# A RWKV, attention and mixture-of-experts block: the final gather-and-add stage moved into the last body of the recurrence

### Which function is being tuned?

```python
xn = _layernorm(x)
x = x + L1_attn(xn) + L1_ffn(xn)      # L1_attn: the recurrence
...
# inside L1_ffn: every token takes two rows of exp_out, weighted by its gates
exp_out = jnp.einsum('ecf,efd->ecd', hmid, W2) + b2[:, None, :]
gate = gates[t_flat, e_flat] * kp.astype(flat.dtype)
p_g = jnp.minimum(p_eff, capacity - 1)
moe = jnp.zeros((N, d), flat.dtype).at[t_flat].add(exp_out[e_flat, p_g] * gate[:, None])
return x + moe.reshape(Bb, Tt, d)
```

### What was edited?

`combine` is gone. In the last body of the recurrence GpSimd issues the gathers (sets of buffers in the tiles `chn` and `w1`, which nothing else uses any more in this body; three sets of one group), VectorE does the additions at given ticks of the two periods and the rest behind them, and the sync engine loads the sums, stores the results and loads the next sums into four buffers. Groups 14 and 15, whose sums are made in this body, are added to in `x1` and stored to the output from there. The order of the groups is 0, 1, 2, 3, 4, 14, 5 to 13, 15.

```diff
@@ -1041,7 +1041,12 @@
     return places
 
 
-def recurrence(pr, io, c):
+TAIL_SETS = 3
+TAIL_ORDER = [0, 1, 2, 3, 4, N // GT - 2, *range(5, N // GT - 2), N // GT - 1]
+TAIL_TICKS = ({5: 0, 9: 1, 13: 2, 17: 3, 21: 4}, {1: 5, 4: 6, 8: 7, 12: 8, 16: 9, 20: 10})
+
+
+def recurrence(pr, io, c, slot, gate):
 
     nc = pr.nc
     NCH = GT // CH
@@ -1085,6 +1090,13 @@
         ex, ey = sb("ex", [P, EU, D]), sb("ey", [P, EU, D])
         ext, eht = sb("ext", [P, DC, ET]), sb("eht", [P, 4, ET])
         places = expert_places()
+        gathered = [ctx.enter_context(nc.semaphore(f"gathered{i}")) for i in range(TAIL_SETS)]
+        flat_chn = chn[:, :, :, :].rearrange("p i c (a n) -> p i (c a) n", n=D)
+        flat_w1 = w1[:, :, :].rearrange("p c (a n) -> p c a n", n=D)
+        tail_y = [[flat_chn[:, 0, :, :], flat_chn[:, 1, :, :]], [flat_chn[:, 2, :, :], flat_chn[:, 3, :, :]], [flat_w1[:, 0, :, :], flat_w1[:, 1, :, :]]]
+        tail_base = [flat_chn[:, 4, :, :], w2[:, 0:G, :], w2[:, G:2 * G, :], eht[:, :, :]]
+        NB = len(tail_base)
+        based = [i for i, n in enumerate(TAIL_ORDER) if n < NG - 2]
 
         def halves(ap, n):
 
@@ -1168,7 +1180,7 @@
                         for q in range(1 - e, QN, 2):
                             dve.memset(pair[e][CH * q:CH * (q + 1), :], 0)
 
-        def two_periods(n_, front, middle, back, ahead, e, more):
+        def two_periods(n_, front, middle, back, ahead, e, more, last=False):
 
             fronts = [None if not front[k] else sum(front[:k]) for k in range(2)]
             middles = [None if not middle[k] else sum(middle[:k]) for k in range(2)]
@@ -1181,6 +1193,18 @@
             with pr.body() as (block, s):
                 @block.sync
                 def _(sp):
+                    def load_base(j):
+
+                        sp.dma_start(tail_base[j % NB], rows(io["s_sum"], TAIL_ORDER[based[j]], GT)).then_inc(s(f"base_here{j % NB}"), 16)
+
+                    def store_sum(j):
+
+                        sp.wait_ge(s("combined"), G * (based[j] + 1))
+                        sp.dma_start(rows(io["out"], TAIL_ORDER[based[j]], GT), tail_base[j % NB]).then_inc(s(f"sum_stored{j % NB}"), 16)
+                        if j and j + 3 < len(based):
+                            sp.wait_ge(s(f"sum_stored{(j - 1) % NB}"), 16 * ((j - 1) // NB + 1))
+                            load_base(j + 3)
+
                     if e is not None:
                         sp.dma_start(ex[:, :, :], rows(io["s_ei"], e * EG, ET)).then_inc(s("ex_here"), 16)
                     if middle[1]:
@@ -1190,6 +1214,9 @@
                         if z is not None:
                             sp.dma_start(tok[:, :, :].rearrange("p g n -> p (g n)"), io["s_tok"][bass.ds((n_ + k - 2) * P, P), :]).then_inc(s("tok_here"), 16)
                             sp.dma_start(x1[:, :, :], rows(io["s_base"], n_ + k - 2, GT)).then_inc(s("x1_here"), 16)
+                        if last and k == 0:
+                            for j in range(NB):
+                                load_base(j)
                         for tick in range(TICKS):
                             if x is not None and tick == RT_TICK + 1 and (k == 0 or ahead):
                                 sp.wait_ge(s("tm_made"), 3 * (x + 1))
@@ -1212,10 +1239,20 @@
                             if middles[0] is not None:
                                 sp.wait_ge(s("mc_made"), G)
                             load_values(sp, s, 1, n_ + 1, "v_here1")
-                        if z is not None:
+                        if last:
+                            for j, i in enumerate(based):
+                                if (i < TAIL_ORDER.index(NG - 2)) == (k == 0):
+                                    store_sum(j)
+                            sp.wait_ge(s("combined"), G * (TAIL_ORDER.index(NG - 2 + k) + 1))
+                            sp.dma_start(rows(io["out"], NG - 2 + k, GT), x1[:, :, :]).then_inc(s("stored"), 16)
+                            sp.wait_ge(s("stored"), 16 * (z + 1))
+                        elif z is not None:
                             sp.wait_ge(s("out_ready"), 2 * (z + 1))
                             sp.dma_start(rows(io["s_sum"], n_ + k - 2, GT), x1[:, :, :]).then_inc(s("stored"), 16)
                             sp.wait_ge(s("stored"), 16 * (z + 1))
+                    if last:
+                        for i in range(NB):
+                            sp.wait_ge(s(f"sum_stored{i}"), 16 * ((len(based) + NB - 1 - i) // NB))
                     if middle[1]:
                         sp.wait_ge(s("v_here0"), 16)
                     if front[1]:
@@ -1647,6 +1684,17 @@
                                                dls[1 - k][:, NCH * i + QN * u:NCH * i + QN * u + QN].unsqueeze(2).to_broadcast([P, QN, HN]),
                                                ALU.mult).then_inc(s("dg_ready"), 1)
 
+                    def gather(i):
+
+                        if i >= TAIL_SETS:
+                            pool.wait_ge(s("combined"), G * (i - TAIL_SETS + 1))
+                        for u in range(G):
+                            for way in range(2):
+                                at = G * TAIL_ORDER[i] + u
+                                pool.indirect_dma_start(out=tail_y[i % TAIL_SETS][way][:, u, :], out_offset=None, in_=io["s_eo"],
+                                                        in_offset=bass.IndirectOffsetOnAxis(ap=slot[:, way, at:at + 1], axis=0)
+                                                        ).then_inc(gathered[i % TAIL_SETS], 16)
+
                     for k in range(2):
                         x, y, z = fronts[k], middles[k], backs[k]
                         if y is not None:
@@ -1664,6 +1712,9 @@
                                 pool.tensor_tensor(one, one, tok[:, u, 2 * D:TOK].unsqueeze(2).to_broadcast([P, HEADS, HN]), ALU.mult).then_inc(s("vb_made"), 1)
                             pool.wait_ge(s("vb_made"), (G + 1) * z + G)
                             pool.tensor_tensor(v, v, wide(lnb[:, :], G), ALU.add).then_inc(s("vb_made"), 1)
+                            if last:
+                                for i in (range(5), range(6, 10))[k]:
+                                    gather(i)
                             pool.wait_ge(s("var_ready"), z + 1)
                             if z:
                                 pool.wait_ge(s("normed"), 2 * z)
@@ -1672,6 +1723,9 @@
                             for u in (2, 3):
                                 pool.wait_ge(s("mt_ready"), G * y + u - 1)
                                 diagonals(k, u)
+                        if last:
+                            for i in (range(5, 6), range(10, len(TAIL_ORDER)))[k]:
+                                gather(i)
 
                 @block.vector
                 def _(dve):
@@ -1819,10 +1873,31 @@
                                 dve.wait_ge(s("ey_stored"), 16 * g)
                             dve.tensor_tensor(ey[:, :, :], ps[5].rearrange("p (u n) -> p u n", u=EU), wide(b2[:, :], EU), ALU.add).then_inc(s("ey_ready"), 1)
 
+                    def combined(i):
+
+                        n = TAIL_ORDER[i]
+                        if n < NG - 2:
+                            j = based.index(i)
+                            base = tail_base[j % NB]
+                            dve.wait_ge(s(f"base_here{j % NB}"), 16 * (j // NB + 1))
+                        else:
+                            base = x1[:, :, :]
+                            dve.wait_ge(s("out_ready"), 2 * (n - (NG - 2) + 1))
+                        dve.wait_ge(gathered[i % TAIL_SETS], 32 * G * (i // TAIL_SETS + 1))
+                        for way in range(2):
+                            if way:
+                                dve.wait_ge(s("first_added"), G * (i + 1))
+                            for u in range(G):
+                                one = base[:, u, :]
+                                dve.scalar_tensor_tensor(one, tail_y[i % TAIL_SETS][way][:, u, :], gate[:, way, G * n + u:G * n + u + 1], one, ALU.mult,
+                                                         ALU.add).then_inc(s("combined" if way else "first_added"), 1)
+
                     for k in range(2):
                         x, y, z = fronts[k], middles[k], backs[k]
                         for tick in range(TICKS):
                             expert(k, tick, 0)
+                            if last and tick in TAIL_TICKS[k]:
+                                combined(TAIL_TICKS[k][tick])
                             if z is not None:
                                 if tick == 0:
                                     first_state(k, z)
@@ -1878,12 +1953,15 @@
                                                       dg[:, :, u % 2, :, :].rearrange("p (r b) c n -> p r b (c n)", b=2), ALU.add).then_inc(s("mt_ready"), 1)
                             for place in range(1, PLACES):
                                 expert(k, tick, place)
+                    if last:
```

(19 more changed lines are left out.)

### What does the profiler show before the change?

One profiled execution on the slowest core, in us unless ns is written; L12 is line 12 of the kernel. 1 busy time (PEld: TensorE's weight loads), 2 busy tenths in 40 slices (PEclk: granted clock), 3 DMA queues, 4 the chain that ended last, 5 costly groups with the idle time before them and its releaser, 6 DMA issues. The chain is left out here.

```text
span 6331.6 us, 168965 instructions
## 1 busy us (share of the span) xinstructions
PE 5023.4 (79%) x75718; PEld 3346.1 (53%) x75718; DVE 3141.8 (50%) x5955; ACT 2033.7 (32%) x3811; POOL 1005.9 (16%) x890
## 2 busy tenths in 40 slices
PE   7799966488888888639998789898989798989710
PEld 5566644233343333634444667676767676767610
DVE  5545568666666664456665334343434343434222
ACT  2211223245555556105665222222222222222100
POOL 1022323100000000215454000000000000000153
PEclk8899988689999999768998989898989898989755
DMA  2222234544444442732443211111111111111058
GB/s 89 87 70 71 66 117 140 157 102 62 62 63 62 63 62 39 193 108 105 155 166 145 77 61 53 61 53 61 53 61 53 60 53 61 53 60 53 20 108 122
DMA packets 473719, 523.16 MB, mean 83 GB/s; under 512 B 112736, under 2 KB 420896, under 8 KB 466848
## 3 DMA queue, kind: packets, MB, share of 16 engines
q1 hardware_dynamic: 435744, 453.51, 27.2%
q0 software_dynamic: 12288, 33.57, 3.2%
q10 hardware_dynamic: 24960, 25.17, 1.2%
HBM read 284.48 MB, written 226.89 MB: 81 GB/s over the span
## 5 line engine op out<-in xcount | busy, mean ns | idle before, releaser
L2409 DVE TENSOR_REDUCE m_part<-m_banks 128x2 f32<-128x1024 f32 (+3 forms) x768 | 702.8, 952 | 436.1 <-PE m_banks L2310 363.3
L2386 ACT ACTIVATE m_pt<-m_banks 128x512 f32<-128x512 f32 (+3 forms) x1536 | 650.2, 493 | 533.5 <-PE m_banks L2333 279.5
L1590 ACT ACTIVATE q_eht<-q_bank,q_b 128x256 f32<-128x256 f32 x512 | 243.3, 475 | 1157.0 <-PE q_bank L1503 1157.0
L1503 PE MATMUL q_bank<-q_ext,q_w 128*128 128x256 f32 x2048 | 588.7, 412 | 14.9 <-ACT q_eht L1590 12.0
L1510 PE MATMUL q_bank<-q_w,q_eht 128*128 128x256 f32 x2048 | 572.6, 404 | 13.4 <-DVE q_ey L1820 13.1
L2306 PE MATMUL m_banks<-m_kt,m_qt 96*128 96x512 bf16 (+3 forms) x1536 | 402.7, 347 | 206.9 <-DMA m_kt<-s_kt 182.5
L2330 PE MATMUL m_banks<-m_qt,m_kt 99*128 99x512 bf16 (+3 forms) x1536 | 449.1, 351 | 8.2 <-ACT m_pt L2386 4.2
L1503 PEld LDWEIGHTS q_bank<-q_ext,q_w 128*128 128x128 f32 x2048 | 374.1, 198 | 90.9 <-ACT q_eht L1590 21.0
L1510 PEld LDWEIGHTS q_bank<-q_w,q_eht 128*128 128x128 f32 x2048 | 370.0, 194 | 79.8 <-issue 15.6
L2306 PEld LDWEIGHTS m_banks<-m_kt,m_qt 96*128 96x128 bf16 x1536 | 115.7, 102 | 487.3 <-DMA m_kt<-s_kt 209.2
L2346 PE MATMUL m_banks<-m_pt,m_v 128*32 128x512 f32 (+3 forms) x3072 | 351.1, 528 | 0.0
(11 more groups left out here) (388 smaller groups left out, 9463.2 us busy)
## 6 DMA issues: line engine op xcount, KB each, us to landing
s_ch<-r_chn SPq DMA_DIRECT2D x16, 2560.0 KB, 9.5
q_chn<-s_ch SPq DMA_DIRECT2D x80, 512.0 KB, 6.0
m_qt<-s_qt SPq DMA_DIRECT2D x192, 128.0 KB, 7.5
m_kt<-s_kt SPq DMA_DIRECT2D x192, 128.0 KB, 8.1
s_tok<-r_tok SPq DMA_DIRECT2D x16, 1032.0 KB, 5.0
q_tok<-s_tok SPq DMA_DIRECT2D x16, 1032.0 KB, 6.8
s_v<-h_v SPq DMA_DIRECT2D x64, 256.0 KB, 3.2
s_ei<-m_zero ACTq DMA_DIRECT2D x16, 1024.0 KB, 14.6
```

Source lines behind the costliest of these rows:

```text
L1503: mm = pe.matmul(ps[4][:, 0:ET], w1[:, i, f * P:(f + 1) * P], ext[:, i, :], start=i == 0, stop=i == DC - 1)
L1590: act.activation(eht[:, f % 4, :], ps[4][:, 0:ET], ACT.Gelu, bias=b1[:, f:f + 1]).then_inc(s("eht_ready"), 1)
L2386: act.activation(pt[:, g % 4, h, q0:512], ps[:, bank, 0:512 - q0], ACT.Exp).then_inc(s("exp_ready"), 1)
L2409: dve.tensor_reduce(part[:, i, 2 * pair:2 * pair + 2, k], ps[:, bank:bank + 2, 0:wd], AX.X, ALU.max).then_inc(s("unit_read"), 1)
```

### How fast was the old version?

| | us |
|---|---|
| time, median of 3 runs | 6335.75 |
| lowest and highest | 6330.96, 6345.93 |
| the profiled execution, its own time | 6333.28 |
| its span in the trace | 6331.6 |

### Did it help?

The edit saved 1.4% of the run time.

| | before | after |
|---|---|---|
| median us | 6333.35 (4 runs) | 6245.81 (4 runs) |
| lowest and highest | 6323.44, 6345.93 | 6243.63, 6261.56 |
| span of the profiled execution | 6331.6 | 6241.8 |

The ratio is 0.9864, 95% interval 0.985 to 0.9878: 1.4% faster, some 87 us.

What follows compares the result with a forecast made beforehand. Bound by the final gathers' transfers: first period to 6046, seventh group 6098, groups 7 to 9 to 6143, eleventh 6175, five more 6250, last addition and store 13, so near 6263; with overlapping waits 6258 us, range 6215 to 6295.

Steps and rivals of the forecast that it cites:

- The end is bound by the gather stage, VectorE is not the limit: Final gather stage: transfers bind, about 15.8 us for each of 16 groups; VectorE needs only 3.8 us of a group.
- Six groups are gathered in the first period, which grows by 15 us: Last recurrence body: groups 0 to 5 gathered in its first period, five additions of 3.8 us lengthen it to 6046.
- The second period opens badly, the seventh group lands near 6098: Second period's start: token rows load only after group 14 is gathered, added and stored; GpSimd needs them before the next gather.
- a landing of 11.5 us before group 14's addition and 9 us for its store: Second period's opening: group 14 lands in a median 11.5 us, is added in 4 and stored in 9.
- Groups 7 to 9 follow at 15 us: Second period, after the seventh group lands: groups 7 to 9 follow 15 us apart, to 6143.
- Then GpSimd waits for the variance and the eleventh group comes 32 us later: Second period: GpSimd waits for the variance behind VectorE's addition, so the eleventh group lands some 32 us later, at 6175.
- Five more at 15 us, 13 us to the end: After the eleventh group: five more groups at 15 us give 6250, the last addition and store take 13.
- On the other side, 6368 us, if issue, landing and addition don't overlap: Gathers with three buffer sets: no overlap, 30 us for each of ten groups from 6068; chance of slower 0.02.
- The 1.8 us that the prediction took for an issue: Gather issue on GpSimd: gathers start 1.8 us apart, so a group's issue takes 8 x 1.8.
- An end near 6263, and "as some of the waits overlap" 6258: End of the span: near 6263, 69 us earlier than before, set at 6258 us for waits that overlap.
- The 5 us taken off the sum: Last step of the forecast: from an end near 6263 to 6258 us, as some of the waits overlap.

### Why was the prediction right?

It said 6258 us in a range of 6215 to 6295; measured were 6245.8 us, 87 us less than the 6333.4 before. The main cause of the gain is the overlap. 128 gathers, whose transfers take 158 us of all 16 engines in either kernel, begin 142 us earlier, in a body that used a tenth of the transfer engines' time before (8% and 10% in its two halves). With the same gathers and additions moved behind the two periods again, in the same body, the kernel took 6310.1 us, 0.9962 of the kernel before, where the change has 0.9864: some 64 of the 87 us hang on the overlap. The other 23 come without it. The trace of that kernel shows a first gather that starts 16 us sooner after the body's start, as the change of stages is gone, and an end 5 us shorter behind the last addition; some 5 us more of its trace stay open.

Point by point:

- *The end is bound by the gather stage, VectorE is not the limit.* Right. From the seventh to the eleventh group VectorE waits 7 to 27 us before each addition, always for gathered rows. The recurrence ends 92 us later in its body than before, and 80 us of gathers still follow it.
- *Six groups are gathered in the first period, which grows by 15 us.* The six were issued there, and the period grew by 21.3 us (102.1 to 123.4). Five additions are 17 us of it; the prediction's own 3.8 us for each gave 19, of which it booked 15 without saying why. With three quarters of the sums' loads left out the period took 118.4 us, so some 5 us are due to the traffic of the loads, a term that the sum had left out.
- *The second period opens badly, the seventh group lands near 6098.* The mechanism was right (the token rows wait for the store of group 14, and GpSimd waits for the token rows), the size wrong: the group was there at 6083.9, 14 us earlier, 3 of them because the body began earlier. The sum had a landing of 11.5 us before group 14's addition and 9 us for its store. Group 14 had already landed and was added at once, and its store took 2.9 us, with no gather under way. This is the step that put the sum too late. With the token rows loaded as soon as the old ones had been read, and nothing else changed, the kernel took 6229.7 us and its trace ended 18 us sooner behind the body's start.
- *Groups 7 to 9 follow at 15 us.* 13.4, 16.2 and 14.1 us: right.
- *Then GpSimd waits for the variance and the eleventh group comes 32 us later.* 30.0 us: right. Two gathers issued ahead of that wait brought the end of the trace 9 us forward (6233.8 us; with the earlier token rows as well 6205.9 us).
- *Five more at 15 us, 13 us to the end.* 76.9 us and 7.4 us. The 13 us were those of 1024 rows at the end of the old stage (12.5 us from its last additions on); now 512 rows are left. In the 77 us lies a wait of 25.7 us for a sum that looks like a loss. It isn't: with six buffers for the sums instead of four it went away and the time stayed (6245.75 us), because the rows of the last group land at nearly the same moment: its addition started only 2.4 us sooner.
- *On the other side, 6368 us, if issue, landing and addition don't overlap.* They do: GpSimd waited 6.2 us once for a free set of buffers and from the eleventh group on never more than 0.3 us, so three sets were enough. The 1.8 us that the prediction took for an issue were a mean over pauses; back to back an issue takes 1.26 us.
- *An end near 6263, and "as some of the waits overlap" 6258.* The end came at 6241.8, 21 us before the sum: 3 us from the start of the body, 11 from the opening of the second period, 6 from the end, 1 from the rest. The 5 us taken off the sum name no wait, and that they brought the forecast nearer is luck.

That the later groups (each 512 tokens, 1 MB of gathered rows) come 14 to 16 us apart (14.7 in the kernel with fewer loads) is not GpSimd's issue, 10 us for 8 gathers, and not the bytes of the sums: with a quarter of them loaded the pace stayed the same. In the kernel without overlap the second to fourth group were added 9.0, 11.3 and 10.2 us apart, and the later ones mostly 14 to 17, with the transfer engines 98% busy from 6130 to 6177 us:

```profile
6093.71 3.38 DVE L1891 SCALAR_TENSOR_TENSOR q_w<-q_chn,gate,q_w 128x256 f32<-128x256 f32 x8 [5.65 <-DMA q_chn<-s_eo,slot]
6105.01 3.38 DVE L1891 SCALAR_TENSOR_TENSOR q_w<-q_w,gate 128x256 f32<-128x256 f32 x8 [7.92 <-DMA q_w<-s_eo,slot]
6115.25 3.38 DVE L1891 SCALAR_TENSOR_TENSOR q_eht<-q_chn,gate,q_eht 128x256 f32<-128x256 f32 x8 [6.87 <-DMA q_chn<-s_eo,slot]
6130.76 3.38 DVE L1891 SCALAR_TENSOR_TENSOR q_chn<-q_chn,gate 128x256 f32<-128x256 f32 x8 [12.13 <-DMA q_chn<-s_eo,slot]
```

The gathers' own packets fill the engines, and each of them takes over three times as long from the fifth group on. The gather queue (packets, MB, share of 16 engines) before the change, 6078 to 6100 and 6126 to 6180 us, then after it, 5936 to 5980 and 6160 to 6202 us:

```profile
q0 software_dynamic: 775, 2.13, 31.6%
q0 software_dynamic: 1398, 3.84, 80.5%
```

```profile
q0 software_dynamic: 1536, 4.20, 33.0%
q0 software_dynamic: 1102, 3.01, 84.8%
```

Share times window times 16 engines over packets gives 0.14 and 0.50 us for a packet before, 0.15 and 0.52 after. After the change the packets of the sixth and seventh group are as slow, at 0.5 us, although GpSimd had stood still for 29 and 21 us ahead of them. So it is neither a backlog nor the plain transfers beside them, of which the quick stretch before had more. What does change at the fifth group is which rows are read. By the reference, run on its inputs, nearly all tokens choose the same two experts, whose 2048 places each are taken by the first four groups, or nearly so; a token that finds no place reads its expert's last row, with a gate of 0. In each of the first four groups all 1024 rows gathered are different; in each of the later ones only 7 to 59 are, and 512 of the reads are of one and the same row. That these repeated rows make the packets slow is likely but not shown: no kernel that gathers other rows for these tokens, or leaves them out, was run, nor gathers without any stores beside them.

### What carries over to other kernels?

When a stage of gathers ends a kernel, move it under a stage that leaves the transfer queues idle, even at the price of a slower stage above: here 92 us more in the body bought 178 us behind it. Once the gathers set the end, look first at the times at which their issuer stands still (18 us for a load moved up, 30 us together with two gathers moved ahead of a wait). The longest wait of the engine that consumes them can be worth nothing: look at what lands next before counting it. And look at which rows the gathers read: here three quarters of them are for groups in which nearly every token's gate is 0.

### What did the runs show of the hardware?

A plain load of 512 KB took 54 us from its issue to its landing while gathers filled the transfer engines, and a store of the same size 2.9 us with no gather under way. The sync engine's issues after the change:

```profile
6054.31 0.37 SPq L1247 DMA_DIRECT2D out<-q_x  x1
6057.23 0.35 SPq L1215 DMA_DIRECT2D q_tok<-s_tok  x1
...
6177.53 0.37 SPq L1198 DMA_DIRECT2D q_w<-s_sum  x1
```

The token rows' load was issued as soon as the store had landed, at 6057.2; the last load, issued at 6177.5, ended VectorE's wait at 6231.1. The Trainium skill, page "DMA: Bandwidth & Descriptors", section "Queues, rings and completion order", says that each transfer engine takes turns between the queues that have work for it, a packet at a time, and that a queue's own descriptors are taken in order. The trace agrees in that loads do get through under the gathers, slowly: from 6160 to 6202 us the sync engine's queue moved 1400 packets and the gathers' queue 1102, at 0.05 and 0.52 us each. How the turns are cut no run here shows.

A gather's instruction on GpSimd takes 0.95 us, its rows landed a median of 11.5 us after the issue in the kernel before. The Trainium skill, page "Perfetto Trace Analysis", section "DMA Instruction — SWDGE (GPSIMD)", has it that such an instruction ends in the profile when the last descriptor is written and not when the data have moved. The trace agrees in that the rows land long after the instruction's end; what the end marks no run here shows. Eight issues take 10 us for a group that takes 14.7.
